# Kernel start reordered: late fetch of W0 and indices, x of pairs 1 to 3 behind the w2 loads, picks behind the passes with ones, z of pair 1 split sooner

**Profiler page.** The page is one execution under the profiler, slowest core; times in us unless marked ns, Lnnn a source line. Parts: engine busy times, 40 slices in busy tenths (PEclk is TensorE's granted clock), DMA queues, the critical chain, the costliest instruction groups (busy, mean ns, idle before and its releaser), DMA issues.

```text
span 344.3 us, 7616 instructions
## 1 busy us (share of the span) xinstructions
PE 335.5 (97%) x1587; PEld 269.8 (78%) x1587; DVE 253.5 (74%) x501; ACT 229.7 (67%) x636; POOL 188.0 (55%) x284
## 2 busy tenths in 40 slices
PE   7899998999999999999999999999999999999995
PEld 7845556878888888888888888888888888888884
DVE  2689989977777777777777777676777777777644
ACT  1149746767777777777686867676767777766640
POOL 1207898746656565655555556565455645565420
PEclk9999999999999999999999999999999999999999
DMA  7996692999889878888998797979898889886532
GB/s 190 413 406 165 147 323 79 245 312 296 240 255 240 251 241 253 254 242 229 248 250 255 232 263 233 255 238 251 241 241 268 224 252 243 240 246 200 182 124 93
DMA packets 53523, 82.30 MB, mean 239 GB/s; under 512 B 22513, under 2 KB 23026, under 8 KB 52866
## 3 DMA queue, kind: packets, MB, share of 16 engines
q1 hardware_dynamic: 47904, 62.81, 62.2%
q0 software_dynamic: 5296, 18.91, 17.9%
q10 hardware_dynamic: 306, 0.39, 0.5%
HBM read 62.16 MB, written 19.92 MB: 238 GB/s over the span
## 4 chain that ended last, share of the span: by engine, by line
PE 81%; DVE 7%; DMA 7%; issue 1%; SPq 1%; ACT 1%; ACTq 1%; POOL 0%; DVEq 0%; POOLq 0%
PE bank L447 50%; PE bank L398 12%; PE bank L317 8%; PE bank L455 4%; PE bank L454 4%; DMA n_sb<-w3t 3%; DMA w_rows<-w,small_sb 3%; PE bank L380 2%; DVE u_table L627 2%; DVE x_hl L627 1%; DVE n L627 1%; DVE w_b L627 1%; DVE s_sb L732 1%; DVE l_hl L627 0%; DVE l_sb L756 0%
## 5 line engine op out<-in xcount | busy, mean ns | idle before, releaser
L447 PE MATMUL bank<-n,x_hl 128*128 128x512 f32 x768 | 189.6, 396 | 0.0
L447 PEld LDWEIGHTS bank<-n,x_hl 128*128 128x128 f32 x768 | 140.2, 189 | 28.5
L949 POOL TENSOR_TENSOR zs<-zw 128x128 f32<-128x128 f32 x64 | 45.0, 703 | 106.9 <-DVE zw L773 106.8
L783 DVE SCALAR_TENSOR_TENSOR out_sb<-s_sb,beta_cols,bank 128x512 f32<-128x512 f32 x63 | 46.9, 747 | 59.4 <-issue 41.6
L926 POOL DMA_INDIRECT r_sb<-r_table,r_at x64 | 66.9, 1046 | 9.8 <-issue 2.6
L398 PE MATMUL bank<-g_hl,l_hl 128*128 128x512 f32 x189 | 53.7, 393 | 0.0
L627 DVE TENSOR_TENSOR x_hl<-x_f,x_hl 128x512 fp32r<-128x512 f32 x64 | 51.1, 798 | 2.0 <-ACT x_hl L516 0.8
L499 ACT CAST w_b<-w_table 128x64 fp32r x128 | 24.4, 243 | 41.5 <-issue 41.5
L529 ACT CAST g_hl<-bank 128x512 fp32r<-128x512 f32 x64 | 37.2, 582 | 17.3 <-PE bank L455 17.0
L493 ACT CAST u_sb<-u_table 128x256 fp32r x128 | 45.4, 403 | 2.0 <-issue 1.7
L627 DVE TENSOR_TENSOR g_hl<-bank,g_hl 128x512 fp32r<-128x512 f32 (+1 forms) x65 | 43.8, 676 | 2.4 <-ACT g_hl L529 2.3
(11 more groups left out here) (119 smaller groups left out, 299.2 us busy)
## 6 DMA issues: line engine op xcount, KB each, us to landing
x_f<-xt SPq DMA_DIRECT2D x64, 256.0 KB, 3.7
s_sb<-sum_batch SPq DMA_DIRECT2D x128, 128.0 KB, 3.8
out<-out_sb SPq DMA_DIRECT2D x63, 256.0 KB, 4.5
w_f<-w_batch SPq DMA_DIRECT2D x32, 128.0 KB
w_batch<-w_rows SPq DMA_DIRECT2D x1, 1792.0 KB, 8.5
u_table<-wpt SPq DMA_DIRECT2D x2, 512.0 KB, 6.1
wbase_sb<-wbase SPq DMA_DIRECT2D x1, 1024.0 KB, 9.1
n_sb<-w3t SPq DMA_DIRECT2D x1, 1024.0 KB, 11.5
```

Source lines behind the costliest of these rows:

```text
L447: nc.tensor.matmul(g_ps[even][:, :], x_hl[j][:, k, xp, :], n13[:, k, np_, :], start=(k == 0 and xp == 0 and np_ == 0), stop=False)
L783: nc.vector.scalar_tensor_tensor(out_sb[slot], s_sb[slot][:, :], beta_cols[:, bass.ds(t, 1)], out_ps[even][:, :], ALU.mult, ALU.add).then_ ...
L949: nc.gpsimd.tensor_tensor(zs[even][:, :], zw[even][:, 0:128], zw[even][:, 128:256], ALU.add).then_inc(zs_ready, 1)
```

**Timings so far.**

| what | value |
|---|---|
| median of three runs | 346.67 us (346.41 to 346.92) |
| profiled execution | 346.24 us, span 344.3 us |
| TensorE busy | 335.5 us, 97% of the span |
| VectorE busy | 253.5 us, 74% |
| ScalarE busy | 229.7 us, 67% |
| GpSimd busy | 188.0 us, 55% |
| chain that ended last | TensorE 81%, VectorE 7%, DMA 7% |
| granted TensorE clock | full speed over the whole span |
| DMA rate | mean 239 GB/s; 406 to 413 GB/s in the second and third fortieth after the first |

**Reference program.**

```python
x = x + (einsum('bct,bcd->bdt', x, W0[subjects]) + bias[subjects][:, :, None])
base = einsum('bsi,oi->bso', x, W_base)
h = einsum('bsi,ji->bsj', x, Wt)
z = einsum('bsj,brj->bsr', h, A1[e])
l = einsum('bsr,bor->bso', z, B_w[e])
x = x + base + einsum('bso,po->bsp', l, Wp) * scaling1[e][:, None, None]
x = x + einsum('bct,bcd->bdt', x, W2[conditions])
H = einsum('btd,od->bto', x, W3)
xa = einsum('btd,brd->btr', x, A3[a])
x = x + H + einsum('btr,bor->bto', xa, B3[a]) * scaling3[a][:, None, None]
# x is (128, 64, 512) float32; the ranks are 16, with 4 adapters e and 8 adapters a
```

**Patch.** W0 and the adapter indices are no longer the first transfers of ScalarE's queue; ScalarE issues them once the second half of wpt has landed, indices first. SyncE fetches x of pair 0 only, stores the high parts of `r_table`, stores the first w2 rows, then the low parts of `r_table`, loads w2 of groups 0 and 1, and only then x of pairs 1 to 3. VectorE adds the identity to the gathered w2 ahead of the low parts of `r_table`. The product with `pick_e` moves from between pair 0's passes to behind the eight passes with ones, and VectorE makes the picks later, in pair 0. The split of z of pair 1 moves into pair 0: on ScalarE behind the high part of w2 of group 1, on VectorE ahead of the last pick and of the low part of w2.

```diff
--- before.py
+++ after.py
@@ -262,15 +262,16 @@
                 sp.dma_start(r_table[RANKS * hl:RANKS * hl + E1 * RK, :], qn_part.bitcast(f32)).then_inc(table_stored, 16)
                 sp.dma_start(r_table[RANKS * hl + E1 * RK:RANKS * hl + RANKS, :], q3_part.bitcast(f32)).then_inc(table_stored, 16)
 
-            for j in range(GP):
-                fetch_x(j, j)
+            fetch_x(0, 0)
             store_r_table(0, r_hi_ready, qn_hi, q3_hi)
-            store_r_table(1, r_lo_ready, qn_lo, q3_lo)
             sp.wait_ge(w2_plus_i, 1)
             sp.dma_start(w2_batch[0:FIRST, :], w2_rows[0:FIRST, :]).then_inc(w2_first_stored, 16)
+            store_r_table(1, r_lo_ready, qn_lo, q3_lo)
             sp.wait_ge(w2_first_stored, 16)
             for h in range(2):
                 fetch_w2(h, h)
+            for j in range(1, GP):
+                fetch_x(j, j)
             for t in range(GP, GP + 2):
                 sp.wait_ge(x_ready, t - GP + 1)
                 fetch_x(t, t - GP)
@@ -426,6 +427,7 @@
                     pe.wait_ge(n13_ready, k + 1)
                     for part in range(2):
                         nc.tensor.matmul(bank[7][:, :], ones_r[:, :], n13[:, k, part, :], start=(k == 0 and part == 0), stop=False)
+                picked_coupling()
                 nc.tensor.matmul(bank[7][:, :], pick_e[0:64, :], qn_sb[0:64, :], start=False, stop=False)
                 pe.wait_ge(pick_a_ready, 1)
                 nc.tensor.matmul(bank[7][:, :], pick_a[:, :], q3_sb, start=False, stop=True).then_inc(sum_done, 1)
@@ -447,7 +449,6 @@
                             nc.tensor.matmul(g_ps[even][:, :], x_hl[j][:, k, xp, :], n13[:, k, np_, :],
                                              start=(k == 0 and xp == 0 and np_ == 0), stop=False)
                     if isinstance(h, int) and t == 0:
-                        picked_coupling()
                         channel_products(0, 0, 1)
                     need(pe, r_loaded[parity * GP + j], 16 * group_use(h, parity))
                     need(pe, z_ready, t + 1)
@@ -475,9 +476,6 @@
         @block.scalar
         def _(act):
             act.dma_start(subj_i[:, :], subjects).then_inc(loaded["subjects"], 16)
-            for copy in range(2):
-                act.dma_start(w0_f[64 * copy:64 * copy + 64, :, :], w0t).then_inc(loaded["w0"], 16)
-            act.dma_start(adapters_sb[:, :, :], adapters.to_broadcast([128, 2, B])).then_inc(loaded["adapters"], 16)
 
             def load_subjects(h, j):
                 return nc.values_load_multi_w_load_instructions(
@@ -535,6 +533,10 @@
 
             act.wait_ge(ones_ready, 1)
             nc.scalar.copy(ones_r[:, :], ones[:, :]).then_inc(ones_r_ready, 1)
+            act.wait_ge(wpt_loaded[1], 16)
+            act.dma_start(adapters_sb[:, :, :], adapters.to_broadcast([128, 2, B])).then_inc(loaded["adapters"], 16)
+            for copy in range(2):
+                act.dma_start(w0_f[64 * copy:64 * copy + 64, :, :], w0t).then_inc(loaded["w0"], 16)
             act.wait_ge(loaded["subjects"], 16)
             first_subjects = [load_subjects(0, j) for j in range(GP)]
             second_subjects = [load_subjects(1, j) for j in range(GP)]
@@ -597,7 +599,8 @@
                     even = j % 2
                     if not isinstance(h, int) or t >= 1:
                         g_high(t - 1, 1 - even)
-                    z_high(t, even)
+                    if not isinstance(h, int) or t != 1:
+                        z_high(t, even)
                     if j < GP - 1 or before_end(h, 1):
                         z_swap(t + 1, 1 - even)
                     if j < 1 or before_end(h, 1):
@@ -610,6 +613,7 @@
                         pair_w0(load_subjects(h + 2, j), parity, j)
                     if isinstance(h, int) and t == 0:
                         w2_high(1, 1)
+                        z_high(1, 1)
                         l_high(0, 0)
                         act.wait_ge(sum_done, 1)
                         nc.scalar.copy(sum_f, bank[7][:, :]).then_inc(sum_ready, 1)
@@ -715,13 +719,13 @@
             minus_hi(w0_table[64:128, :, :], w0_f[64:128, :, :], w0_table[64:128, :, :]).then_inc(w0_table_ready, 1)
             dve.wait_ge(pt_hi_ready, 1)
             minus_hi(pt_hl[64:128, :], bank[6][64:128, :], pt_hl[64:128, :]).then_inc(pt_ready, 1)
+            dve.wait_ge(w2_gathered, 16)
+            nc.vector.tensor_scalar(w2_rows[:, 0:C * C:C + 1], w2_rows[:, 0:C * C:C + 1], 1.0, None, ALU.add).then_inc(w2_plus_i, 1)
             dve.wait_ge(r_hi_ready, 1)
             minus_hi(q3_lo, q3_sb, q3_hi).then_inc(r_lo_ready, 1)
             dve.wait_ge(qn_ready, 1)
             dve.wait_ge(r_hi_ready, 2)
             minus_hi(qn_lo, qn_sb[0:E1 * RK, :], qn_hi).then_inc(r_lo_ready, 1)
-            dve.wait_ge(w2_gathered, 16)
-            nc.vector.tensor_scalar(w2_rows[:, 0:C * C:C + 1], w2_rows[:, 0:C * C:C + 1], 1.0, None, ALU.add).then_inc(w2_plus_i, 1)
             dve.wait_ge(w0_table_ready, 1)
             nc.vector.memset(l_sb[:, :, :], 0.0).then_inc(zeroed, 1)
             dve.wait_ge(pg_done, 2)
@@ -798,26 +802,25 @@
             dve.wait_ge(zeroed, 1)
             evacuate_l(0, 0)
 
-            def pick_e_rows():
-                dve.wait_ge(v_done, 1)
-                nc.vector.tensor_tensor(v_pick[0:64, 0:64], bank[4][0:64, 0:E1 * RK], ident[0:64, 0:64], ALU.mult).then_inc(v_ready, 1)
-                dve.wait_ge(v_ready, 1)
-                nc.vector.reduce_sum(v1_col[0:64, :], v_pick[0:64, 0:64], axis=AXIS_X).then_inc(v_ready, 1)
-                dve.wait_ge(v_ready, 2)
+            dve.wait_ge(v_done, 1)
+            nc.vector.tensor_tensor(v_pick[0:64, 0:64], bank[4][0:64, 0:E1 * RK], ident[0:64, 0:64], ALU.mult).then_inc(v_ready, 1)
+            dve.wait_ge(v_ready, 1)
+            nc.vector.reduce_sum(v1_col[0:64, :], v_pick[0:64, 0:64], axis=AXIS_X).then_inc(v_ready, 1)
+            dve.wait_ge(v_ready, 2)
+            nc.vector.tensor_tensor(v_pick[:, :], bank[4][:, E1 * RK:RANKS], ident[:, :], ALU.mult).then_inc(v_ready, 1)
+
+            def picks():
                 nc.vector.tensor_scalar(pick_e[0:64, :], adapters_sb[0:64, 0, :], place_f[0:64, 1:2], v1_col[0:64, 0:1],
                                         ALU.is_equal, ALU.mult).then_inc(pick_e_ready, 1)
-                nc.vector.tensor_tensor(v_pick[:, :], bank[4][:, E1 * RK:RANKS], ident[:, :], ALU.mult).then_inc(v_ready, 1)
-
-            def pick_a_rows():
                 dve.wait_ge(v_ready, 3)
                 nc.vector.reduce_sum(v3_col[:, :], v_pick[:, :], axis=AXIS_X).then_inc(v_ready, 1)
+
+            def coupled_picks():
                 dve.wait_ge(v_ready, 4)
                 dve.wait_ge(own_a_ready, 1)
                 dve.wait_ge(picked_done, 1)
                 nc.vector.scalar_tensor_tensor(pick_a[:, :], bank[5][:, 0:B], v3_col[:, 0:1], own_a[:, :], ALU.add, ALU.mult
                                                ).then_inc(pick_a_ready, 1)
-
-            pick_e_rows()
 
             def fold_beta():
                 for i, half in enumerate((256, 128)):
@@ -844,13 +847,16 @@
                         evacuate_out(t - 2, even, (j + 2) % GP, h if j < 2 else h + 1)
                     if not isinstance(h, int) or t >= 1:
                         g_low(t - 1, 1 - even)
-                    z_low(t, even)
+                    if not isinstance(h, int) or t != 1:
+                        z_low(t, even)
                     if j < GP - 1 or before_end(h, 1):
                         z_sum(t + 1, 1 - even)
                     if isinstance(h, int) and t == 0:
+                        picks()
                         x_low(2, 2)
-                        pick_a_rows()
                         evacuate_l(0, 1)
+                        z_low(1, 1)
+                        coupled_picks()
                         w2_low(1, 1)
                         l_low(0, 0)
                     if isinstance(h, int) and t == 3:
```

**Estimate beforehand.** The prediction took TensorE, 97% busy at full clock, as the bound. Its terms, 0 + 0 + 1.0 - 0.5, came to about +0.5 us, giving 347.1 us, range 345.6 to 348.4.

**Effect.** New time over old: 1.0051, so slower.

| what | before | changed |
|---|---|---|
| median | 346.09 us (345.57 to 347.63, 10 runs) | 348.05 us (346.86 to 349.28, 10 runs) |
| ratio, 95% interval | 1 | 1.0051 (1.0032 to 1.0069) |
| profiled execution, span | 346.24 us, 344.3 us | 346.90 us, 344.8 us |

The changed kernel is slower by about half a per cent, some 1.8 us by the ratio (the two medians differ by 1.96). Its profiled execution is among its fastest, only 0.66 us above that of before. So this trace shows what costs in every execution and hides a part of what scatters; the experiments have to supply that.

What follows compares the result with a forecast made beforehand.

Steps and rivals of the forecast that it cites:

- VectorE waits for w2 ahead of the low parts, TensorE has other work, so it counts 0: Start, before pair 0: VectorE now waits for w2 before the table's low parts; TensorE has other work there, counted 0.
- the gather shrinks by 1 to 2 us: Start, gather of w2: its 11.23 us shrink by 1 to 2 us as three x loads leave that stretch; needed, not gained.
- fetching W0 later leaves the bytes ahead of wbase as they are and counts 0: Start, loads: fetching W0 later leaves the bytes ahead of wbase unchanged, counted about 0.
- the pick behind z of pair 1 delays the low part of w2 by 1.0 us, half of it comes back: Pair 0 into pair 1: last pick behind z of pair 1 starts w2's low part 1.0 us later; some 0.5 us returns.
- The way to the other side: Pairs 0 and 1: ScalarE splits w2 about 1 us sooner, z waits (0.46, 0.74 us) are gained; 345.5 us; faster 0.27.

**Why the direction was right and the size too small.**

The forecast was +0.5 us, to 347.1 us, from the order of picks and z alone. The loads, that is all that the change does ahead of pair 0, were counted as nothing. Measured are 348.05 us and a ratio of 1.0051 (1.0032 to 1.0069), about 1.8 us. The direction was right, and one term of the sum was missing. The forecast stood on 346.67 us, the first three runs of the kernel before; on its median of ten, 346.09, the same sum gives 346.6, and the measured time lies 1.5 us above that. That the direction came out right is in part luck: the picks and z do cost time (0.8 us alone), but by the medians the larger part came from the loads, which the forecast had put at nothing.

**Main cause: the identity for w2, put earlier on VectorE, sets GpSimd's products to run beside VectorE's low parts.** The kernel before with only two of the changes, x of pairs 1 to 3 fetched behind w2 and the identity added to w2 earlier, took 1.0047 of before (1.0033 to 1.0060); with the late fetch as well, so all that the change does ahead of pair 0, it was 1.0036 (1.0013 to 1.0059). With the place of x alone it was 0.9994 (0.9976 to 1.0012); with both parts, but GpSimd's first two products held until the low parts of the table were done, 0.9990 (0.9975 to 1.0004). So in the medians 2 us hang on when GpSimd's products start; in the two traces it is about 1.4 us, beside 0.78 us of a late load that the hold can't have caused. In the trace of the changed kernel the steps are these:

```profile
24.71 0.68 DVE L631 TENSOR_TENSOR out_sb<-out_sb 128x512 fp32r<-128x512 f32 x1
...
24.96 1.34 POOL L915 TENSOR_TENSOR beta_sum<-w_rows,bias_rows 128x512 f32<-128x512 f32 x1 [6.89 <-DVE w_rows L723]
...
25.31 1.53 DVE L631 TENSOR_TENSOR g_hl<-out_sb,g_hl 64x512 fp32r<-64x512 f32 x1
...
26.37 1.37 POOL L915 TENSOR_TENSOR beta_prod<-w_rows,bias_rows 128x512 f32<-128x512 f32 x1
...
26.89 0.48 DVE L730 MEMSET l_sb<- 128x512 f32 x1
```

A subtraction of 512 values on each partition takes 0.68 us when it starts ahead of GpSimd's product, at 24.71, and 1.53 us when it comes behind GpSimd's start, at 25.31: GpSimd's first product runs from 24.96 to 26.30, and the subtraction ends 0.54 us behind it, at 26.84; the clearing of l, VectorE's next operation, starts at 26.89. GpSimd's product is slower too, 1.34 us against 1.04 before, when no subtraction ran at its start. The low parts of u take 6.46 us, against 5.81 before and 4.87 with GpSimd held. From the low part of pt to that of x of pair 0, VectorE needs 14.36 us in the changed kernel, 13.49 before, 12.26 with GpSimd held. The Trainium skill, page SBUF — State Buffer, section SBUF: two separate sides, says that VectorE and GpSimd share a pair of ports as an exclusive lock, which a VectorE operation with two SBUF inputs and a GpSimd operation that reads SBUF take for the whole instruction. By that rule the subtraction waits for the product to end, and the trace agrees: the 1.53 us reach 0.54 us beyond the product's end.

**The step "VectorE waits for w2 ahead of the low parts, TensorE has other work, so it counts 0".** The wait itself was indeed small (0.15 us). What the step left out is what the identity releases: GpSimd waits for it, and its products are the neighbour that slows VectorE. TensorE had the work, but VectorE did not have the slack: TensorE began the 24 n13 products at 28.65 instead of 29.47, and this lead of 0.82 us went into a wait of 0.83 us for x of pair 0.

**The step "the gather shrinks by 1 to 2 us".** It shrank by 0.45 us, from 11.23 to 10.78, and landed 2.6 us sooner mostly because it started 2.1 us sooner, behind a w3t that landed sooner.

**The step "fetching W0 later leaves the bytes ahead of wbase as they are and counts 0".** Right in time: that part alone took 0.9993 of before (0.9979 to 1.0006). It was not without effects: with it alone the product that needs wbase began at 11.75 instead of 12.84, so wbase did come sooner, and TensorE then waited 1.98 us for the identity added to w3t, which on VectorE stands behind the work on the indices. In the changed kernel VectorE waited 0.50 us for the indices, until 13.86, and TensorE 0.62 us for that identity, but the whole of what precedes had come sooner, and TensorE's next step began at 15.80 instead of 16.51.

**The step "the pick behind z of pair 1 delays the low part of w2 by 1.0 us, half of it comes back".** The mechanism was right, the size a little small. The two durations that the forecast names, 0.3 us for the low part of z and 0.35 for the pick, add up to 0.65 and not to 1.0. In the trace the low part of z started at 50.51, behind ScalarE's high part, and took 0.58 us, the pick started at 51.13, and the low part of w2 started 1.28 us later than before (51.39 against 50.11), the w2 product of group 1 at 52.93 (forecast 52.7), and the waits of 0.46 and 0.74 us for z went. The next w2 product came at 58.66 instead of 57.91, so of the 1.22 us by which the first was late some 0.5 came back, as forecast. With only the picks and z changed, the kernel took 1.0023 of before (1.0008 to 1.0039), 0.8 us. Not foreseen was the clock: TensorE stood idle 2.05 us for the pick, and the granted clock was 0.54 of full speed from 51.5 to 55 us, so near its lower level of 1.2 GHz. The pick's product took 2.08 us instead of 1.12. With seven extra passes in that wait the clock stayed at 1.00 and the product took 1.13 us, but in the traces only 0.15 us of the way to pair 3 were gained (18.79 against 18.94 us), because the low part of w2 and then VectorE's reduction of l held TensorE anyway. In the run with the picks alone the slow clock reached pair 1's twelve passes, which took 4.03 us instead of 2.96. The Trainium skill, page TensorE: Matmul & The Clock Gate, section What's actually happening, has the array's clock halved by a gate when TensorE has been idle; the traces without and with the seven passes agree, but a wait of 2.0 us near 16 us, with the late fetch alone, left the clock at 1.00.

**The way to the other side, "both waits for z are pure gain, 345.5 us".** Both waits did go, but ScalarE's split of w2 came at 49.67 instead of 49.47, not sooner, so the pick had to wait.

**Left open.** wt, the load of Wt, landed late in some executions: TensorE waited 0.53, 1.48 and 0.78 us for it in three of the six profiled kernels that had both x behind w2 and the earlier identity, and never in the other five. Whether this is chance, and how much it makes of the scatter of 2.4 to 4.7 us in the four kernels with all the loads changed, was not separated. With the loads as changed and the picks as before, VectorE's stretch was short in the profiled execution (12.59 us, with the slow subtraction of 1.53 us but low parts of u of 4.64 us), so the meeting of the two engines depends on the moment as well. Holding GpSimd's products was measured without the late fetch and with the picks of before, not in the changed kernel itself.

**What to carry to other kernels.**

Before an operation is put earlier, list who waits for its semaphore: what it releases may run beside the chain that counts and slow it, as GpSimd's products did here to VectorE's subtractions (0.68 to 1.53 us). If that happens, hold the released work with one more wait rather than undoing the move; here this took 1.0047 to 0.9990. And an operation that TensorE needs for once-only work should not stand behind the split of a later pair on the same engine, since the time it holds TensorE can also cost the clock.

**What the hardware showed that I had not expected.**

- VectorE beside GpSimd: a 64x512 subtraction took 0.67 to 0.68 us with no GpSimd product running and 1.53 us in all six traces in which GpSimd's first product of w2 had started 0.35 or 0.36 us ahead of it. That product took 1.33 or 1.34 us in those six and 1.04 us in the other five, so the product is slowed as well.
- The clock fell behind waits of TensorE of 2.05, 2.09 and 2.22 us near 40 to 52 us (0.54 in one stretch of 3.5 us), yet not behind one of 2.0 us near 16 us, in the run with the late fetch alone. No trace here shows what makes the difference.
